# Second-layer bias moved from matmuls to a VectorE add, with a new order of the steps

**Profiler page.** One profiled execution on the slowest core, in us unless ns is written; L12 is line 12 of the kernel. 1 busy time (PEld: TensorE's weight loads), 2 busy tenths in 40 slices (PEclk: granted clock), 3 DMA queues, 4 the chain that ended last, 5 costly groups with the idle time before them and its releaser, 6 DMA issues.

```text
span 2034.9 us, 36910 instructions
## 1 busy us (share of the span) xinstructions
PE 1936.1 (95%) x14764; PEld 1430.7 (70%) x14796; DVE 1588.7 (78%) x4411; ACT 953.6 (47%) x1866; POOL 149.6 (7%) x206
## 2 busy tenths in 40 slices
PE   6879999999999999999999999999999999999987
PEld 3457777777777777777777777777777777777764
DVE  3367888787888878787888878788887878888764
ACT  2354544454444455544444455454445544445431
POOL 0000000000000000000000001000000100000000
PEclk9889999999999999999999999999999999999999
DMA  4100000000000000000000000000000000000000
...
DMA packets 23739, 44.84 MB, mean 22 GB/s; under 512 B 2704, under 2 KB 2960, under 8 KB 23568
## 3 DMA queue, kind: packets, MB, share of 16 engines
...
## 4 chain that ended last, share of the span: by engine, by line
PE 65%; DVE 26%; issue 3%; ACT 3%; POOL 2%; DMA 0%; ACTq 0%; SPq 0%; DVEq 0%; POOLq 0%
PE bank_b L478 20%; PE bank_a L478 19%; PE bank_b L645 7%; PE bank_a L645 7%; DVE stats_a L918 3%; DVE xs_a L1095 2%; DVE xs_b L1095 2%; DVE stats_b L918 2%; PE bank_b L722 2%; PE bank_b L741 2%; DVE t_ln_b L942 2%; DVE t_ln_a L942 1%; PE bank_a L620 1%; PE bank_b L620 1%; POOL rstd_a L1226 1%
## 5 line engine op out<-in xcount | busy, mean ns | idle before, releaser
L645 PE MATMUL bank_b<-w_vo_h,hT_b 128*128 128x512 f16 x512 | 169.1, 381 | 0.0
L645 PE MATMUL bank_a<-w_vo_h,hT_a 128*128 128x512 f16 x512 | 167.9, 379 | 0.0
L478 PE MATMUL bank_a<-hT_a,w_grav_h 128*128 128x256 f16 x640 | 113.4, 273 | 6.6 <-ACT hT_a L810 6.6
L478 PE MATMUL bank_b<-hT_b,w_grav_h 128*128 128x256 f16 x640 | 112.7, 275 | 1.9 <-ACT hT_b L810 1.5
L478 PE MATMUL bank_b<-hT_b,w_lang_h 128*128 128x256 f16 x640 | 112.6, 273 | 0.0
L478 PE MATMUL bank_a<-hT_a,w_lang_h 128*128 128x256 f16 x640 | 112.3, 273 | 0.0
L645 PE MATMUL bank_b<-w_vo_l,hT_b 128*128 128x512 f16 x256 | 97.8, 382 | 0.0
L645 PE MATMUL bank_a<-w_vo_l,hT_a 128*128 128x512 f16 x256 | 97.0, 379 | 0.0
L478 PE MATMUL bank_a<-hT_a,zg_a 128*128 128x256 f16 x768 | 89.1, 273 | 0.0
L478 PE MATMUL bank_b<-hT_b,zg_b 128*128 128x256 f16 x768 | 89.1, 273 | 0.0
L478 PE MATMUL bank_a<-hT_a,zl_a 128*128 128x256 f16 x768 | 89.1, 273 | 0.0
...
## 6 DMA issues: line engine op xcount, KB each, us to landing
...
```

The lines of the kernel that those rows point to most:

```text
L478: mm = pe.matmul(to, left(a, t), right(b, t), start=start and n == 0, stop=stop and n == len(sums) - 1, skip_group_check=shared)
L645: mm = pe.matmul(bank[s][1 + half][:], hT[s][a][:, dt, half * P:(half + 1) * P], w[b][:, dt, :], start=dt == 0 and a == b, stop=dt == DT - ...
```

**Old kernel.**

| | before |
|---|---|
| time, median of 3 | 2038.52 us |
| profiled execution: time / span | 2036.65 us / 2034.9 us |
| PE busy | 1936.1 us (95%) |
| PEld busy | 1430.7 us (70%) |
| DVE busy | 1588.7 us (78%) |
| ACT busy | 953.6 us (47%) |
| POOL busy | 149.6 us (7%) |
| mean granted clock of TensorE | 0.991 |
| chain that ended last | PE 65%, DVE 26%, issue 3%, ACT 3%, POOL 2% |

**Task.**

```python
h = relu(layernorm(x)); x = x + layer0(h, wq, wk, adj, bm)       # attention over 512 columns, adj as weight
h = relu(layernorm(x)); x = x + layer1(h, adj, W_lang, W_grav, W_V, W_O)   # two kernels, cosine and Gaussian
h = relu(layernorm(x)); x = x + layer2(h, adj, bias)
h = relu(layernorm(x)); x = x + layer3(h, adj, ...)              # as layer 1, own weights

def layer2(x, adj, bias):                # support = kernel = adj
    W = adj * adj
    return einsum('bnf,nm->bmf', x, W) + bias        # bias: 512 values, the same for each row
```

**Change tried.**

`bias_parts`, `bias3`, `pick3` and their semaphore go, and with them the bias matmul of each bank. A new step BB adds the bias row, as loaded, to `xs` on VectorE, once for each of the two row blocks of a sample, after the layer norm has read `xs` and before the product is added. The lists of PE, ACT, DVE and POOL are new for head, loop and tail. In the preparation the maximum's transpose of one job (MR) now mostly stands behind the first tile of the next (SQ0, TU), and the first sample's layer steps wait for their split weights. An unused small tile `plus_one` is filled by GpSimd.

The code, and the lists of PE and DVE for the loop and of PE for the start of the head; those left out are reordered in the same way:

```diff
-FRONT_STEPS, DVE_STEPS, ACT_STEPS = 3, 20, 1
+FRONT_STEPS, DVE_STEPS, ACT_STEPS = 3, 22, 1
...
     "pe": {
         "head": """
-            W0AD W0MR W0SQ0 W0SQ1 W0SQ2 W0SQ3 W1MR W1SQ0 W1SQ1 W1SQ2 W1SQ3 W2MR W2TU W3PR0 W3PR1 W3PR2 W3PR3
-            W3MR W4SQ0 W4SQ1 W4SQ2 W4SQ3 W4MR W5SQ0 W5SQ1 W5SQ2 W5SQ3 a0QA W5MR W6TU W7PR0 W7PR1 W7PR2 W7PR3
...
+            W0MR W0AD W0SQ0 W0SQ1 W0SQ2 W0SQ3 W1SQ0 W1MR W1SQ1 W1SQ2 W1SQ3 W2TU W2MR W3PR0 W3PR1 W3PR2 W3PR3
+            W4SQ0 W3MR W4SQ1 W4SQ2 W4SQ3 W5SQ0 W4MR W5SQ1 W5SQ2 W5SQ3 W6TU W5MR W7PR0 W7PR1 W7PR2 W7PR3 W6MR
...
         "loop": """
-            A0QA A0AH0 A0AH1 b1T A0QK b1G0 b1G1 b1L0 a3T b1L1 a3G0 a3G1 a3L0 a3L1 a3GG a3GL b1GG a3TG a3V0 a3TL
-            a3RL b1GL b1TG a3V1 b1V0 b1TL b1RL b1V1 a3KT a3V2 a3V3 b1KT b1V2 b1V3 a3Y0 a3Y1 b1Y0 b1Y1 A0AT0
-            A0AT1 A0AT2 A0AT3 B0QA A0OT b2S B0AH0 B0AH1 A1T A1G0 B0QK A1G1 A1L0 b3T A1L1 b3G0 b3G1 b3L0 b3L1
-            b3GG b3GL A1GG b3TG b3V0 b3TL b3RL A1GL A1TG b3V1 A1V0 A1TL A1RL A1V1 b3KT b3V2 b3V3 A1KT A1V2 A1V3
-            b3Y0 b3Y1 A1Y0 A1Y1 B0AT0 B0AT1 B0AT2 B0AT3 B0OT A2S""",
+            b0AT3 b0OT A0QA A0AH0 A0AH1 a2S A0QK b1T b1G0 b1G1 b1L0 b1L1 a3T b1GG a3G0 a3G1 a3L0 a3L1 a3GG a3GL
+            a3TG a3V0 a3TL a3RL b1GL a3V1 b1TG b1V0 b1TL b1RL b1V1 a3KT a3V2 a3V3 b1KT b1V2 b1V3 a3Y0 a3Y1 b1Y0
+            b1Y1 A0AT0 A0AT1 A0AT2 A0AT3 A0OT B0QA B0AH0 B0AH1 b2S B0QK A1T A1G0 A1G1 A1L0 A1L1 b3T A1GG b3G0
+            b3G1 b3L0 b3L1 b3GG b3GL b3TG b3V0 b3TL b3RL A1GL A1TG A1V0 A1TL b3V1 A1RL b3KT b3V2 b3V3 A1V1 A1KT
+            A1V2 A1V3 b3Y0 b3Y1 A1Y0 A1Y1 B0AT0 B0AT1 B0AT2""",
...
     "dve": {
         "loop": """
-            A0BS0 A0BS1 a1Y0 a1Y1 A0ST a2BS0 a2BS1 a2ST A0N a2N b0RS b0OM0 b0OM1 a2H0 a2H1 A0H0 b0X0 b0X1 A0H1
-            b1BS0 b1BS1 b1ST a2S0 A0QM b1N A0AH0 A0AH1 b1T0 a2S1 a3BS0 a3BS1 b1T1 a3ST A0Q a3N a3T0 B0BS0 A0E0
-            a3T1 A0E1 a3G0 a3G1 B0BS1 a3L0 B0ST A0E2 b1G0 a3L1 B0N a3DG b1G1 b1L0 b1L1 A0E3 a3DL b1DG a3RW a3RL
-            A0E4 a3BG b1DL a3K a3V0 b1RW b1RL b1BG b1K a3KT a3V1 b1V0 b1KT b1V1 a3Y0 a3Y1 B0H0 B0H1 b1Y0 b1Y1
-            b2BS0 b2BS1 b2ST b2N A0RS A0OM0 A0OM1 b2H0 b2H1 A0X0 A0X1 A1BS0 A1BS1 A1ST B0QM b2S0 A1N B0AH0 b2S1
-            A1T0 B0AH1 b3BS0 A1T1 b3BS1 b3ST B0Q b3N b3T0 b3T1 B0E0 B0E1 A1G0 b3G0 b3G1 B0E2 A1G1 b3L0 b3L1 b3DG
-            b3DL A1L0 B0E3 A1L1 A1DG b3RW b3RL A1DL b3BG b3K b3V0 A1RW A1RL A1BG A1K b3KT B0E4 b3V1 A1V0 A1KT
-            A1V1 b3Y0 b3Y1""",
+            A0BS0 A0BS1 A0ST a1Y0 a1Y1 a2BS0 a2BS1 a2ST A0N a2N A0H0 b0RS b0OM0 b0OM1 A0H1 a2H0 a2H1 b0X0 b0X1
+            b1BS0 b1BS1 b1ST A0QM A0AH0 A0AH1 b1N a2BB0 a2BB1 b1T0 b1T1 A0Q a2S0 a2S1 a3BS0 a3BS1 a3ST b1G0 a3N
+            B0BS0 b1G1 a3T0 A0E0 a3T1 A0E1 A0E2 a3G0 a3G1 A0E3 b1L0 a3L0 a3L1 B0BS1 b1L1 a3DG b1DG a3DL a3RW
+            a3RL a3BG B0ST A0E4 b1DL a3K b1RW b1RL b1BG b1K a3V0 a3KT b1V0 b1KT a3V1 b1V1 a3Y0 a3Y1 B0N B0H0
+            b1Y0 b1Y1 b2BS0 b2BS1 b2ST B0H1 b2N A0RS A0OM0 A0OM1 b2H0 b2H1 A0X0 A0X1 A1BS0 B0QM A1BS1 A1ST B0AH0
+            B0AH1 A1N b2BB0 b2BB1 A1T0 A1T1 B0Q b2S0 b2S1 b3BS0 b3BS1 b3ST A1G0 b3N B0E0 A1G1 A1L0 b3T0 B0E1
+            b3T1 b3G0 b3G1 B0E2 A1L1 A1DG b3L0 B0E3 b3L1 b3DG b3DL b3RW b3RL b3BG b3K A1DL A1RW A1RL A1BG A1K
+            b3V0 b3KT b3V1 A1V0 A1KT A1V1 B0E4 b3Y0 b3Y1""",
...
                         pe.wait_ge(uv_done[s], uv_done.at(j + 1, 1))
                     w = weight[which, layer]
+                    if first and half == 0 and not later(j):
+                        pe.wait_ge(w_lo, splits(2 + 2 * layer - 2))
                     for part, ready in enumerate((hTh_done, hTl_done)):
                         if first:
                             pe.wait_ge(ready[s], ready.at(j, 2 * li + half + 1))
...
                 if quarter == 0:
                     pe.wait_ge(zlo_done[s], zlo_done.at(j, 4 * (layer // 2) + 4))
+                    if not later(j):
+                        pe.wait_ge(w_lo, splits(2 + 2 * layer))
                 if quarter == 2:
                     pe.wait_ge(eg_done[s], eg_done.at(j, layer // 2 + 1))
...
             def support(s, j, layer, n):
-                if not later(j):
-                    pe.wait_ge(bias_split, 1)
                 pe.wait_ge(x2_done[s], x2_done.at(j, 2))
-                for mt in range(CT):
-                    pe.matmul(bank[s][mt][:], pick3[:], bias3[:], start=True, stop=False)
                 pe.wait_ge(hh_done[s], hh_done.at(j, 2))
                 hi, lo = terms(CT, "right")
                 left = lambda mt: lambda a, nt: adj2[a][:, nt, mt * P:(mt + 1) * P]
                 right = lambda b, nt: h[s][b][:, nt, :]
                 for mt in range(CT):
-                    multiply(bank[s][mt][:], left(mt), right, hi)
+                    multiply(bank[s][mt][:], left(mt), right, hi, start=True)
                 pe.wait_ge(hl_done[s], hl_done.at(j, 2))
                 for mt in range(CT):
                     multiply(bank[s][mt][:], left(mt), right, lo, stop=True).then_inc(y_ps[s], 1)
...
                 dve_chain.link(dve, dve.scalar_tensor_tensor(xs[s][:, mt, :], bank[s][mt][:], l2_unscale[:],
                                                              xs[s][:, mt, :], ALU.mult, ALU.add), s, j)
+            def add_bias(s, j, layer, nt):
+                dve_chain.link(dve, dve.tensor_tensor(xs[s][:, nt, :], xs[s][:, nt, :], bias_row[:], ALU.add), s, j)
+
             prep_steps = [0]
             def link(ins):
...
                 dve.scalar_tensor_tensor(l2_unscale[:], i_of("adj"), 1.0 / H_SCALE, i_of("adj"), ALU.mult, ALU.mult)
                 link(dve.scalar_tensor_tensor(l2_scale[:], s_of("adj"), H_SCALE, s_of("adj"), ALU.mult, ALU.mult))
-            def bias_parts(s, j, layer, n):
-
-                dve.wait_ge(consts_made, 9)
-                link(dve.tensor_scalar(bias_row[:], bias_row[:], l2_scale[:], None, ALU.mult))
-                link(dve.tensor_scalar(bias3[:], bias_row[:], 1.0, None, ALU.mult))
-                link(dve.tensor_tensor(bias_row[:], bias_row[:], bias3[:], ALU.subtract))
-                link(dve.tensor_scalar(bias3[64:P, :], bias_row[64:P, :], 1.0, None, ALU.mult))
-                link(dve.tensor_tensor(bias_row[64:P, :], bias_row[64:P, :], bias3[64:P, :], ALU.subtract))
-                dve.tensor_scalar(bias3[96:P, :], bias_row[96:P, :], 1.0, None, ALU.mult).then_inc(bias_split, 1)
-
             def adj_split_lo(s, j, layer, n):
                 dve.wait_ge(adj_hi, 1)
                 dve.scalar_tensor_tensor(wqk[1][:], wqk_f[:], s_of("qk"), wqk[0][:], ALU.mult,
...
                 li = layer // 2
                 col = slice(li, li + 1)
-                dve.wait_ge(consts_made, 10)
+                dve.wait_ge(consts_made, 7)
                 dve.wait_ge(prep_exp, 2)
                 dve.tensor_scalar(inv_gates[:, li, 0:1], small[:, col], 1.0, 1.0 / K_SCALE, ALU.add, ALU.mult)
...
                 dve.tensor_scalar(norm_floor[:, col], s_of(f"lang{layer}"), EPS * EPS * H_SCALE, None, ALU.mult)
                 dve.tensor_scalar(v_unscale[:, col], i_of(f"vo{layer}"), 1.0 / K_SCALE, None, ALU.mult)
                              "FA": factors,
                              "BS": statistics, "ST": mean_and_variance, "N": normalise, "H": h_lo, "AH": adj_h_lo, "QM": q_max, "Q": q_less,
                              "E": exponentials, "RS": sums, "OM": out_odd, "X": add_0, "T": turned_lo,
                              "L": project_lo("lang"), "G": project_lo("grav"), "DL": lang_norms, "DG": grav_norms,
                              "RW": lang_rows, "RL": lang_kernel, "BG": grav_kernel, "K": mixture,
-                             "V": values_lo, "KT": k_lo, "Y": add_1_3, "S": add_2})
+                             "V": values_lo, "KT": k_lo, "Y": add_1_3, "S": add_2, "BB": add_bias})
         @block.gpsimd
         def _(pool):
...
             def constants(s, j, layer, n):
                 pool.memset(ident[:], 0.0).then_inc(consts_made, 1)
-                pool.memset(pick3[:], 0.0).then_inc(consts_made, 1)
+                pool.memset(plus_one[:], 1.0).then_inc(consts_made, 1)
                 pool.memset(minus_half[:], -0.5).then_inc(consts_made, 1)
                 pool.wait_ge(consts_made, 3)
                 pool.affine_select(out=ident[:], in_=ident[:], compare_op=ALU.not_equal, fill=1.0, base=0,
                                    pattern=[[-1, P]], channel_multiplier=1).then_inc(consts_made, 1)
-                for n, part in enumerate((pick3[0:1, :], pick3[64:65, :], pick3[96:97, :], PT[0][0][:, :, C:C + 2],
+                for n, part in enumerate((PT[0][0][:, :, C:C + 2],
                                           PT[1][0][:, :, C:C + 2])):
                     pool.wait_ge(consts_made, 4 + n)
                     pool.memset(part, 1.0).then_inc(consts_made, 1)
             def off_diagonal(s, j, layer, n):
                 pool.wait_ge(c_landed, LOADS)
-                pool.wait_ge(consts_made, 9)
```

(97 more changed lines are left out.)

**Estimate beforehand.** The prediction took the loop as bound by TensorE's work plus a little that VectorE imposes. From 2038.5 us it took 10 for the loop and 5 for the preparation: 2023.5, given as 2024 us, between 2006 and 2041.

**Effect.** Change in run time: -0.29%.

| | before | after |
|---|---|---|
| time, median | 2037.1 us (7 runs, 2035.7 to 2038.7) | 2031.6 us (7 runs, 2029.7 to 2032.6) |
| ratio, 95% interval | | 0.9971, 0.9959 to 0.9982 |
| span of the profiled execution | 2034.9 us | 2030.0 us |
| first and last start of the u and v exponentials of slot a | 120.5, 1834.3 us | 100.5, 1826.5 us |
| one loop pass | 117.71 us | 118.25 us, some 119.9 us |

A forecast was written before the change was run, and what follows sets the result against it.

The forecast's parts named there:

- The time per pass is PE's work plus a little that VectorE imposes: Loop: PE busy 115.3 of 118.0 us, so dropping four bias matmuls saves 0.86 us a pass, 13.8 us over 16 passes.
- I take 10 us net from the loop: Loop: 13.8 us of PE work saved, little of VectorE's adds on the path, possible PE waits; 10 us net gain.
- it might wait there: Loop: PE meets the turn and the projection with nothing between them, and may wait there; no separate size given.
- In the new list the adds stand behind the norm, where VectorE would wait: Loop, VectorE: four adds, 2.6 us a pass, fall where it would wait for transposes and ScalarE's copy; little on the path.
- The strongest way to the other side: Loop: adds fall into the norm chain, PE waits, 1.7 us a pass or 28 us; 2061 us in all; slower 0.12.
- I expect about 5 us back: Preparation: PE stands 12.9 us ahead of the maximum's transposes; reordering and no bias splitting on VectorE return about 5 us.

**Why the prediction was wrong.**

It forecast 15 us less (10 from the loop, about 5 from the preparation), from 2038.5 to 2023.5 us; the kernel became 5.5 us faster, 2031.6 against 2037.1 us. The direction was right; both terms were badly off, and in the loop even the sign. In the two traces the preparation was over 20.0 us earlier, 15 more than forecast, and loop and tail took 15.1 us longer, 25 us worse than forecast. That the time still lay between the 2006 and 2041 us of the forecast is luck: the two errors cancelled in part.

**The main cause of the outcome.** The reordered preparation makes the kernel 17.1 us faster: with its head lists alone, and everything else as before, it took 2019.9 us. The new lists of the loop and the tail take 23.5 us of it away: with them as well, and the bias still on TensorE, it took 2043.4 us. Moving the bias to VectorE, which also drops its splitting in the preparation, gives 11.8 us back in these lists, to 2031.6 us. 17.1 - 23.5 + 11.8 = 5.4.

**"The time per pass is PE's work plus a little that VectorE imposes" failed.** It was read from a share, 115.3 us busy of 118.0 us (the pass itself takes 117.7 us). So the four bias matmuls of a pass were priced in full, 0.86 us. But the pass has stretches with different limits. From the residual add to the next projection the chain through VectorE ended last, although TensorE was busy for 16.4 of 17.0 and 17.1 of 18.6 us there. Five pieces of the chain of the kernel before, from one such stretch (start, length, what; those between are left out), end with the q and k rows, behind which the projection follows:

```profile
997.01 1.29 DVE xs_b L1001 x2
998.90 1.21 DVE stats_b L918 x2
1001.48 0.96 DVE t_ln_b L942 x2
1002.44 1.27 DVE PTl_a L959 x2
1003.85 0.29 PE bank_a L516
```

The bias matmuls stood in just these stretches. Without them, and with no other change, the product of layer 2 started 0.43 us sooner in this stretch (0.90 instead of 1.33 us behind the start of `turn_out`, TensorE's transpose of layer 0's result), but the projection only 0.06 us sooner (9.32 instead of 9.38 us), and the pass went from 117.71 to 117.62 us: of 0.86 us of TensorE's work 0.09 us was on the path. An almost full engine may still have slack at the place that matters.

**"I take 10 us net from the loop" failed.** The loop and tail took 15.1 us more. In a steady pass TensorE is busy 0.5 us less and idle 1.1 us more (3.4 against 2.4 us). In slot a the new list sets `turn_out` directly behind the attention matmuls, where the q and k columns had stood between, and TensorE waits 1.04 us there for VectorE, against 0.15 us; in slot b VectorE's list now has a low part of the other slot (`h_a` below, 0.60 us) ahead of the sums, and the wait is 1.38 us against 0.80. Between this wait and the transpose of the normed tile for layer 1 (the turn) TensorE now does in one piece the q and k columns, adj times h, the product of layer 2 and the q and k rows; before, the rows stood behind the turn in both slots, and the columns of slot b ahead of `turn_out`. The chain after the change shows it (start, length, what; L547 is `turn_out`, L557 the turn):

```profile
979.62 0.60 DVE h_a L947
980.22 0.27 DVE rs_b L986 x4
980.50 0.40 DVE tmp_b L991
980.90 0.14 issue
981.03 1.06 PE bank_b L547 x8
982.10 5.81 PE bank_a L476 x60
987.91 0.11 PE bank_a L514
988.01 0.44 PE bank_a L516 x4
988.45 0.67 PE bank_b L557 x6
989.14 0.61 ACT hT_b L808
989.80 6.86 PE bank_b L476 x60
```

Before, VectorE's add, statistics, norm and low parts filled that place of the chain. Now 8.1 us of unbroken TensorE work do. That is why a matmul there counts in full: with the bias on TensorE the pass in these lists took 119.00 us, without any bias 118.12 us. Behind the turn the projection now waits 0.47 us for ScalarE in slot b as well as in slot a; that it might wait there was foreseen. But the other limit is close: with the q and k columns of slot b moved ahead of slot a's `turn_out`, its wait fell from 14.8 to 6.7 us between 300 and 1900 us, and the pass shortened only by 0.13 us, as VectorE's chain then ended last in that half of the pass. Two limits so close leave little to win by mending one wait.

**"In the new list the adds stand behind the norm, where VectorE would wait" held.** Leaving them out took 0.13 us off a pass and nothing measurable off the time (2032.1 us). The strongest way to the other side, the adds in VectorE's chain, is real as well, in another order: directly behind the product's add, in the old lists, the same adds gave 2092.0 us, 55 us slower. There a full-clock pass took 120.5 us, 2.8 us more for two pairs of adds of 1.4 us each, and seven of the last 14 passes lost up to 1.7 us more with a fall of the clock. The price of this work is between next to nothing and 55 us, by where it stands. The Trainium skill ("PSUM — Partial Sum Buffer", Engine vs sequencer instructions) says that VectorE's queue is strict FIFO and that matmuls start in program order; the trace of these adds in the old lists agrees, the turned tile's low part started only when the adds ahead of it were through, and TensorE waited 1.48 us for it.

**"I expect about 5 us back" from the preparation was mis-sized; it was 17.1.** The row used, 12.9 us of idle time ahead of the maximum's transposes, holds only TensorE's waits just in front of them. With the new head lists alone these waits fell by 8.4 us, to 4.5 us; the first transpose, which now stands in front, takes over the wait for the loads (10.8 us, and 10.2 us before). But the transpose had stood ahead of work that was ready, so VectorE's and ScalarE's work on one matrix (scale, high and low parts) and TensorE's on the next ran after one another. The last maximum's transpose of the preparation, before and then after:

```profile
114.86 0.29 PE L708 MATMUL bank_b<-ident,abs_max 128*128 128x128 f32 x1 [0.81 <-issue]
```

```profile
89.28 0.45 PE L706 MATMUL bank_b<-ident,abs_max 128*128 128x128 f32 x1 [3.42 <-issue]
```

It came 25.6 us earlier. Part of the gain is the clock. The stretch up to the first u and v exponential of slot a holds the same 289 matmuls in the kernel before and in the one with the new head lists alone. Its windows, in this order:

```profile
0.00:120.49 120.49, 85.38 (x289) 47.31 (x289) 46.45 (x144) 36.22 (x84) 3.70 (x16) 0.90 0.25 83
0.00:102.95 102.95, 79.44 (x289) 44.63 (x289) 49.09 (x141) 36.76 (x85) 3.69 (x16) 0.96 0.29 97
```

Of the 17.5 us between them 5.9 us are busy time: the same matmuls, at a granted clock of 0.96 instead of 0.90. The other 11.6 us are TensorE's idle time, 23.5 instead of 35.1 us, and so more than the 8.4 us that the waits in front of the transposes gave. Whether the clock rose because the gaps were filled is not shown by a run of its own.
